# Attention and mixture of experts on one core: one or two scores issued ahead of value products and jobs

### What does this kernel compute?

```python
b, s, _ = query.shape
Q = heads(query, Wq, bq)
K = heads(key, Wk, bk)
V = heads(value, Wv, bv)
scores = jnp.einsum('bhqd,bhkd->bhqk', Q, K) / jnp.sqrt(jnp.float32(D))
scores = scores + adj[None, None, :, :]
scores = jnp.where(mask == 0, jnp.float32(-jnp.inf), scores)
weights = jax.nn.softmax(scores, axis=-1)
out = jnp.einsum('bhqk,bhkd->bhqd', weights, V)
out = out.transpose(0, 2, 1, 3).reshape(b, s, E)
return jnp.einsum('bse,ef->bsf', out, Wo.T) + bo
```

### What was edited?

TensorE keeps a count of the scores that it has issued. In a step with value products it issues the score of the next unit in front of them; in a step with a job it issues one more score than so far in front of the job, at most two units past the step. The score of a step whose score has been issued is not issued again. The number of instructions, the banks, the waits of each score and the order of work on the other engines stay as they are.

```diff
@@ -1211,6 +1211,14 @@
                     pe.wait_ge(s_added, u - 2)
                 pe.matmul(ps_s[u % 3][:, :], qs[G % QK_RING][:, h, P * qt:P * qt + P], ks[G % QK_RING][:, h, :],
                           start=True, stop=True).then_inc(s_score, 1)
+
+            scored = [0]
+
+            def scores_until(u):
+
+                while scored[0] <= min(u, UNITS - 1):
+                    score(scored[0])
+                    scored[0] += 1
 
             def transposes(s):
                 h, kt = (s - LAG) // 4, (s - LAG) % 4
@@ -1345,15 +1353,19 @@
             for s in range(FIRST, LAST):
                 if s == UNITS + 27:
                     keep_warm(WARM["norm"])
-                if 0 <= s < UNITS:
-                    score(s)
+                scores_until(s)
                 if LAG <= s < UNITS + LAG:
                     transposes(s)
+                ahead = 0
                 G, kt = (s - PV_AT) // 16 - 1, (s - PV_AT) % 16 // PV_EVERY
                 if 0 <= G < 4 * B and (s - PV_AT) % 16 in range(0, 4 * PV_EVERY, PV_EVERY):
+                    ahead += 1
+                    scores_until(s + ahead * (s >= 0))
                     pv(G, kt)
                 for j in jobs:
                     if s in (j.first, j.step):
+                        ahead += ahead < 2
+                        scores_until(s + ahead * (s >= 0))
                         fill(j, s)
                 if s in AHEAD:
                     fill_slot()
```

### What does the profiler show before the change?

How to read it: one execution, slowest core, us unless ns; L and a number is a source line. 1 busy time by engine, 2 the same in 40 slices (tenths; PEclk the granted TensorE clock), 3 DMA queues, 4 the chain that set the end, 5 groups by cost and what they waited for, 6 DMA issues and landing times.

```text
span 767.5 us, 14932 instructions
## 1 busy us (share of the span) xinstructions
PE 713.7 (93%) x5258; PEld 564.5 (74%) x5258; DVE 607.6 (79%) x1443; ACT 487.6 (64%) x821; POOL 236.6 (31%) x233
## 2 busy tenths in 40 slices
PE   7779999989999999998789998999999999999994
PEld 4445565646565566554668778999999999999994
DVE  6876897799788888884678965988888888888752
ACT  1676888878886889795313103766676666666652
POOL 7436704353172700001321010133333333333313
PEclk9999999999999999999999999999999999999998
DMA  7583525422541411001510015677777777777522
GB/s 259 144 251 102 144 79 144 130 66 66 152 131 42 131 43 42 1 29 57 167 52 29 27 42 206 206 204 210 208 211 202 215 199 202 211 202 212 166 42 28
DMA packets 78365, 100.82 MB, mean 131 GB/s; under 512 B 5728, under 2 KB 55264, under 8 KB 78304
## 3 DMA queue, kind: packets, MB, share of 16 engines
q1 hardware_dynamic: 72160, 91.65, 39.9%
q0 software_dynamic: 6144, 8.39, 6.3%
HBM read 82.20 MB, written 17.83 MB: 130 GB/s over the span
## 4 chain that ended last, share of the span: by engine, by line
PE 73%; DVE 12%; issue 6%; DMA 3%; POOL 2%; ACT 2%; SPq 1%; DVEq 0%; POOLq 0%; ACTq 0%
PE ps_t L1222 10%; PE ps_u L1233 7%; PE ps_t L1301 7%; PE ps_t L1302 7%; PE ps_t L1303 7%; PE ps_s L1212 5%; PE ps_s L1415 4%; PE ps_s L1417 4%; PE ps_s L1416 4%; PE ps_m L1255 3%; PE ps_u L1301 2%; PE ps_u L1302 2%; PE ps_u L1303 2%; DVE pt L915 2%; DVE sp L907 2%
## 5 line engine op out<-in xcount | busy, mean ns | idle before, releaser
L751 ACT ACTIVATE sp<-sp,mn 128x512 f32<-128x512 f32 x256 | 180.9, 720 | 56.9 <-DVE mn L907 56.0
L907 DVE CUSTOM_DVE_ANT_0 sp<-ps_s,am 128x512 f32<-128x512 f32 x256 | 172.0, 686 | 54.7 <-PE ps_s L1212 53.8
L1222 PEld LDWEIGHTS ps_t<-ident,sp 128*128 128x128 f32 x1024 | 124.1, 141 | 54.2 <-issue 26.3
L1222 PE MATMUL ps_t<-ident,sp 128*128 128x128 f32 x1024 | 156.0, 275 | 7.5 <-DVE pt L915 3.8
L1301 PE MATMUL ps_t<-x_hi,w_hi 128*128 128x256 f32 x384 | 110.6, 288 | 2.7 <-DVE x_lo L1148 2.7
L1302 PE MATMUL ps_t<-x_lo,w_hi 128*128 128x256 f32 x384 | 108.0, 281 | 0.0
L1303 PE MATMUL ps_t<-x_hi,w_lo 128*128 128x256 f32 x384 | 107.8, 281 | 0.0
L722 POOL DMA_INDIRECT xg<-xn_rows,idx x32 | 38.0, 1186 | 209.9 <-DVE wt L1143 205.1
L1212 PE MATMUL ps_s<-ks,qs 96*128 96x512 bf16 x256 | 98.3, 387 | 1.5 <-DMA ks<-k_parts 1.4
L758 ACT ACTIVATE pt<-ps_t 128x512 f32<-128x512 f32 x160 | 93.5, 585 | 9.1 <-PE ps_u L1233 8.6
L873 ACT ACTIVATE gl<-ps_t 128x256 f32<-128x256 f32 x96 | 36.8, 384 | 70.5 <-PE ps_t L1303 69.7
(11 more groups left out here) (229 smaller groups left out, 1459.1 us busy)
## 6 DMA issues: line engine op xcount, KB each, us to landing
raw<-in_WgT SPq DMA_DIRECT2D x32, 512.0 KB, 4.1
raw<-in_WuT SPq DMA_DIRECT2D x32, 512.0 KB, 3.8
wd<-in_WdT SPq DMA_DIRECT2D x32, 512.0 KB, 4.4
q_stacks<-parts SPq DMA_DIRECT2D x48, 128.0 KB
qs<-q_stacks SPq DMA_DIRECT2D x15, 384.0 KB, 4.5
mk<-in_mask SPq DMA_DIRECT2D x14, 256.0 KB, 6.1
k_parts<-parts SPq DMA_DIRECT2D x24, 128.0 KB
am<-in_adj SPq DMA_DIRECT2D x3, 1024.0 KB, 7.6
```

What stands on the lines that cost most here:

```text
L751: act.activation(sp[u % SP_RING][:, :], sp[u % SP_RING][:, :], ACT.Exp, bias=mn[:, u % SP_RING:u % SP_RING + 1], scale=-1.0).then_inc(s_ex ...
L907: dve.tensor_tensor_reduce(sp[u % SP_RING][:, :], ps_s[u % 3][:, :], am[b % 2][:, qt, :], 1.0, LARGEST, ALU.add, ALU.min, mn[:, u % SP_RIN ...
L1222: i = pe.transpose(ps_t[s % 3][:, P * qt:P * qt + P], sp[(4 * h + qt) % SP_RING][:, P * kt:P * kt + P], ident[:, :])
```

### What were the times without the change?

| | before |
|---|---|
| time, median of 3 runs | 766.27 us (764.77 to 767.36) |
| the profiled execution's own time | 769.41 us |
| its span | 767.5 us |
| granted TensorE clock, mean | 0.988 of full speed |
| PE (TensorE matmul) busy | 713.7 us, 93% |
| DVE (VectorE) busy | 607.6 us, 79% |
| ACT (ScalarE) busy | 487.6 us, 64% |
| POOL (GpSimd) busy | 236.6 us, 31% |

### What was expected?

TensorE, the fullest engine, mostly bounds the kernel, except where VectorE, fed late, becomes the limit; winning back 2.2 us in some 3.6 batches, 8 us, gave 758.5 us, range 750.5 to 766.0 us.

### What happened to the run time?

The edit saved 1.3% of the run time.

| | before | after |
|---|---|---|
| time, median of 6 runs | 765.01 us (764.59 to 767.36) | 755.60 us (754.26 to 759.14) |
| ratio after / before | | 0.9872, 95% interval 0.9850 to 0.9894 |
| the profiled execution's own time | 769.41 us | 756.17 us |
| its span | 767.5 us | 754.2 us |

The change made the kernel 9.4 us faster (765.01 minus 755.60), 1.3%. The two profiled executions differ by 13.3 us of span, more than the medians do, because the profiled execution of before lay 4.4 us above its median (769.41 minus 765.01). So the stages have to be compared one by one before the spans are.

A forecast was written before the change was run, and what follows sets the result against it.

The forecast's parts named there:

- 2.2 us in each of some 3.6 batches: Attention batches, first and last overlapping with the edges: time won back by feeding VectorE scores early, 8 us in all.
- 1.9 us of 4.51 us: From a job's end at 150.20 us to the next value products: 4.51 us, four plain steps of 0.66 us, about 1.9 us lost.
- nearly half: Share of the estimated loss of about 5 us a batch expected back, as VectorE masks during the products: 2.2 us.
- the longest stretch: Among stretches where the chain passes through VectorE: VectorE is busy throughout, early feeding only lets it begin sooner, not all returns.
- The 5 us that the forecast put as the loss of a batch: All stretches of a batch where the chain passes through VectorE, counted alike: about 5 us lost, an estimate.
- The way to the other side: Early scores wait for unemptied banks, 0.69 us in two steps of four batches: about 5.5 us more, 771.8 us; slower 0.12.

### Why was the prediction right, and where its terms were off?

**The main cause.** TensorE issued some scores too late for VectorE; VectorE fell behind, and TensorE then waited for VectorE's copies. The early scores took most of that wait away: from 100 to 350 us TensorE idled 6.2 us for these copies before (4.5 us ahead of value products, 1.7 us ahead of transposes) and 1.3 us after. The clearest place is the step in which value products and the last output projection stand together (1.06 and 1.13 us in the timeline), step 33 of a batch's 64. In the kernel before (L1233 are the value products, L1285 the projection, L1212 a score, L907 the masking, L920 statistics of a layer norm, L1275 transposes of a normalization, L915 the copy of transposes):

```profile
148.07 1.06 PE L1233 MATMUL ps_u<-pt,va 128*32 128x512 f32 x8
...
149.07 1.13 PE L1285 MATMUL ps_m<-w_o,attnT 128*128 128x256 f32 x4
...
150.04 0.38 PE L1212 MATMUL ps_s<-ks,qs 96*128 96x512 bf16 x1
...
150.46 0.69 DVE L907 CUSTOM_DVE_ANT_0 sp<-ps_s,am 128x512 f32<-128x512 f32 x1 [1.06 <-PE ps_s L1212]
...
151.68 0.42 DVE L920 BATCH_NORM_STATS2 stats<-x 128x6 f32<-128x256 f32 x1
...
152.47 0.66 PE L1275 MATMUL ps_m<-ident,us 128*128 128x128 f32 x4
...
153.87 0.69 DVE L915 COPY pt<-ps_t 128x512 f32<-128x512 f32 x1
...
154.71 1.06 PE L1233 MATMUL ps_u<-pt,va 128*32 128x512 f32 x8 [0.93 <-DVE pt L915]
```

The score comes behind both blocks, at 150.04 us; VectorE idles 1.06 us for it, then works without a pause until the copy that the next value products wait for, and TensorE idles 0.93 us there. After the change, same step (L1241 are the products, L1293 the projection):

```profile
143.81 0.38 PE L1212 MATMUL ps_s<-ks,qs 96*128 96x512 bf16 x1
...
144.12 1.07 PE L1241 MATMUL ps_u<-pt,va 128*32 128x512 f32 x8
...
144.82 0.67 DVE L907 CUSTOM_DVE_ANT_0 sp<-ps_s,am 128x512 f32<-128x512 f32 x1
...
145.12 0.39 PE L1212 MATMUL ps_s<-ks,qs 96*128 96x512 bf16 x1
...
145.35 1.03 PE L1293 MATMUL ps_m<-w_o,attnT 128*128 128x256 f32 x4
...
149.15 1.06 PE L1241 MATMUL ps_u<-pt,va 128*32 128x512 f32 x8
```

The score stands ahead of the products, VectorE masks it while they run, its idle time is gone, and the next products start without a wait: 5.03 us from products to products instead of 6.64 us. This repeats in three batches, 1.6 us each, about half of the gain. It is shown from both sides: with early scores in all steps except those with products and a job together, the stretch stayed at 6.64 us; and in the kernel before, with no early score, shortening by 0.50 us the VectorE work that follows its idle time (statistics over 16 of 256 columns) gave 0.51 us back in this stretch. For the other stretches the cause is read from the traces and from which early scores bring the gain; VectorE's work was not changed there.

**Direction and size.** The forecast was 758.5 us, a gain of about 8 us; it was 755.60 us, 9.4 us less than before by medians, and 9.48 us by the traces between the value products of step 29 and those of step 265, two blocks before the last. The direction held, and so did the wait that it named, TensorE standing behind a VectorE that is fed late. The size, "2.2 us in each of some 3.6 batches", came near by errors that offset each other.

First, the loss behind the step with the last output projection was read as 1.9 us of 4.51 us, by counting four plain steps. One of the four also holds the transposes of a normalization (at 152.47 us in the rows above; 0.44 us in the chain of waits after the change), so 1.4 us were lost there, and 0.2 us more in the projection itself (1.06 us in the chain before, 0.86 us after). Second, all of these 1.6 us came back, where "nearly half" was forecast: the chain over the 5.03 us after is TensorE's own work without a pause. In the longest stretch, where half projections and transposes follow each other (steps 41 to 49), less than all came back, as forecast: the chain still runs through VectorE, from 159.17 to 167.66 us before and from 153.84 to 161.04 us after. Third, from the products of step 1 in a batch to those of step 1 in the next, the three batches behind the first gained 3.5, 3.4 and 2.8 us (84.41 to 80.90, 84.28 to 80.89 and 74.58 to 71.80 us), and the first batch, which has no earlier batch's outputs to work on, lost 0.2 us from step 29 on. So it was about 3.2 us in three batches and not 2.2 us in 3.6. The 5 us that the forecast put as the loss of a batch were an estimate, which no run measured. The median of three runs before, 766.27 us, less 8 us is 758.3 us; the forecast stood 0.2 us above its own sum.

**Which steps.** The prediction put the idle VectorE down to steps that have products and a job. Early scores in those alone gave a ratio of 0.9900 against 0.9872 for the whole change; early scores in all other steps gave 0.9954. The prediction named no such other step. Their part lies where VectorE is busy throughout, from step 41 to step 49 of a batch: the two stretches there gained 0.44 and 0.64 us in the full change, 0.35 and 0.73 us with early scores only outside the steps with products and a job, and nothing to speak of (0.14 us more and 0.15 us less time) with early scores only in those. That steps with a job alone, ahead of and within this stretch, bring it is likely, but they were not tried one by one.

**The short stretches.** The prediction counted every stretch in which the chain passes through VectorE as partly recoverable. Two of these in a batch begin with value products that have no job with them (steps 1 and 17). Nothing came back there: each went from 4.70 to 4.84 us. The wait for VectorE's copy turned into one for ScalarE. In the chain of waits before, and then after:

```profile
109.05 0.34 PE ps_s L1212
...
110.11 0.61 DVE pt L915
...
110.86 0.63 PE ps_t L1222 x4
```

```profile
105.72 0.71 ACT sp L751
106.43 0.49 ACT us L824
106.92 0.61 ACT sp L751
107.53 0.50 ACT pt L758
...
108.07 0.66 PE ps_t L1230 x4
```

ScalarE copies the summed products (`us`) ahead of the next exponential and copy, and the transposes wait for that copy. Where TensorE sets the pace, the new order costs a little: from transposes to transposes over a step with products and the next one it is 2.41 us before (102.90 to 105.31) and 2.46 us after (98.81 to 101.27), since transposes right behind the products take 0.59 us and not 0.44 us, while the score there had taken 0.32 us and not 0.22 us.

**The way to the other side** did not happen. The price was a score that waits for its bank ahead of work that would have filled the wait. TensorE's idle time ahead of scores was 4.1 us, 4.0 of it for a DMA and none to speak of for a bank. Never issuing more than one score ahead, which needs a bank less early, gave the same time (ratio 0.9876). With early scores only in steps with products and a job TensorE did wait for a score's bank, twice and 0.4 us in all from 100 to 350 us, so such a wait can occur, but it was short.

**What stays open.** The traces differ by another 4 us in the first batch, where a projection waits for the second batch's context from DRAM (3.07 us of idle time before, 0.35 us after). In the traces of the four other kernels this wait was 0, 2.23, 2.46 and 3.00 us; it ends when the load lands, at 58.23 us before and 56.00 us after. The medians leave little room for a gain there, and how much of it the timed runs share can't be read from single executions.

**Two limits in turn.** The Trainium skill, page "Perfetto Trace Analysis", section "Optimization Strategy", says that a kernel can have regimes in which the most contended engine changes, and that interleaving them may help. The trace agrees: VectorE sets the pace for some us behind the step with products and the last output projection, although TensorE is the fuller one over 50 us (46.96 against 44.98 us busy), and working ahead from one regime into the other brought the 1.6 us. The same section of the Trainium skill says that a gap which repeats on the engine that should be full can mean too little PSUM or SBUF for the next tile. Here the gap of 0.93 us ahead of the value products closed with the same three score banks, so it took no more buffers: the order of issue was enough.

### What carries over to other kernels?

Where the fullest engine runs two long blocks in a row, look at what the next engine gets to do meanwhile: if it idles there and is the limit a few us later, putting one short producer ahead of the blocks gives the idle time back, and one was enough here. Size such a gain stretch by stretch, from mark to mark, with every block of the stretch in the count before the rest is called a loss, and only in the stretches where the second engine ends the wait; work saved on it ahead of its idle time brought nothing, behind it one to one. Expect the next engine in line to take over in some stretches, as ScalarE did.

### What did the runs show of the hardware?

TensorE's granted clock fell where the projection waited for the context. The kernel before: busy time, with the clock as the third figure from the right, and the two half projections, the first behind the wait (start, us); then the kernel after.

```profile
58.00:62.00 4.00, 3.64 (x9) 1.95 (x10) 0.70 (x2) 1.18 (x2) 3.21 (x3) 0.65 0.16 37
...
58.36 1.26 PE L1255 MATMUL ps_m<-ctx_sb,w_k 128*128 128x512 f32 x2 [3.07 <-DMA ctx_sb<-in_ctxT]
...
60.70 1.91 PE L1255 MATMUL ps_m<-ctx_sb,w_k 128*128 128x512 f32 x2
```

```profile
54.00:58.00 4.00, 3.65 (x21) 1.46 (x19) 2.44 (x7) 2.80 (x5) 3.74 (x4) 1.00 1.08 228
...
56.13 1.10 PE L1263 MATMUL ps_m<-ctx_sb,w_k 128*128 128x512 f32 x2 [0.35 <-DMA ctx_sb<-in_ctxT]
...
57.50 1.02 PE L1263 MATMUL ps_m<-ctx_sb,w_k 128*128 128x512 f32 x2
```

Behind 3.07 us of idle time the granted clock averaged 0.65 over the next 4 us, part of them at 1.2 GHz and part at 2.4, and the second half projection took 1.91 us; with 0.35 us of idle time the clock stayed at 1.00 and it took 1.02 us. So that wait cost more than its own length. Two other kernels lie between: with early scores only outside the steps with products and a job, the projection waited 2.46 us, the clock averaged 0.60 from 57 to 61 us, and the first half took 2.04 us; with never more than one score ahead it waited 2.23 us, the clock stayed at 1.00, and the halves took 1.10 and 1.02 us.
